# P's low halves on GpSimd, and another order at the end of an image, in a window-attention block

## The diff under test

P's low halves move from DVE to POOL, where each row's pair stands between the normalisation and the split of the input; the maximum's subtraction on DVE now waits for the low half of the row before. At the end of an image, P's high half and transposition for the next image's first row are done at once and not in its second step. Of the convolution, two steps (three in the last image) stand before the last attention, and the next image's first V is split around that attention; the convolution's banks change so that V's banks are free for it. In the first image the attention stands before the first group of taps, and ACT normalises the first half of an input ahead of P's high half. POOL clears five eighths of the tap matrices (three before), half of it before it merges the filters, and DVE one eighth (three before). 28 idle transposes precede the first product, 20 before.

```diff
     TAP_GROUPS = -(-T // WB)
-    WARM_UP = 20
+    WARM_UP = 28
...
-        CONVB = (QKB, SB, VB, QKB, SB, VB, OB, SB)
+        CONVB, CONVB_LAST = (QKB, SB, QKB, SB, OB, QKB, OB, SB), (QKB, SB, VB, QKB, SB, VB, OB, SB)
         CTB = (OB, QKB)
-        LAST_V = max(n for n, bank in enumerate(CONVB) if bank == VB)
+        def conv_banks(i):
+            return CONVB if i + 1 < B else CONVB_LAST
...
-        DVE_CLEARS, ACT_CLEARS = 3 * (TAP_WORDS // 8), 2 * (TAP_WORDS // 8)
+        DVE_CLEARS, ACT_CLEARS = TAP_WORDS // 8, 2 * (TAP_WORDS // 8)
         CLEAR = TAP_WORDS // 16
...
-        CONV_BEFORE, CONV_BEFORE_LAST = 3, 3
+        CONV_BEFORE, CONV_BEFORE_LAST = 2, 3
         LOAD_ROWS, STORE_ROWS = range(2, 2 + EARLY), range(2 + EARLY, 2 + EARLY + KC)
...
                     sp.wait_ge(p_lo, i * R2 + 2 * r + b + 1)
-                    if r:
+                    if r or i:
                         sp.wait_ge(pv_done, i * R1 + r)
...
                         spread_k(i, r)
-                    turn_p(i, r - 1)
+                    if i == 0 or r > 1:
+                        turn_p(i, r - 1)
                 if i + 1 < B:
...
                         store(i, kc, 0, HALF)
+                    turn_p(i, N1)
...
+            def clear_taps(lo, hi):
+                for at in range(lo, hi, CLEAR):
+                    m = nc.gpsimd.memset(taps_f32[:, at:min(at + CLEAR, hi)], 0.0)
+                m.then_inc(taps_zero, 1)
+            half_way = DVE_CLEARS + ACT_CLEARS + 4 * CLEAR
+            pool.wait_ge(bn_ready, 1)
+            clear_taps(DVE_CLEARS + ACT_CLEARS, half_way)
             merge_taps()
-            pool.wait_ge(bn_ready, 1)
-            for lo in range(DVE_CLEARS + ACT_CLEARS, TAP_WORDS, CLEAR):
-                m = nc.gpsimd.memset(taps_f32[:, lo:min(lo + CLEAR, TAP_WORDS)], 0.0)
-            m.then_inc(taps_zero, 1)
+            clear_taps(half_way, TAP_WORDS)
...
+            def p_low(i, r):
+                for b in range(2):
+                    pool.wait_ge(p_hi, i * R2 + 2 * r + b + 1)
+                    nc.gpsimd.tensor_tensor(p_split(1, b), Pw[:, b], p_split(0, b), ALU.subtract).then_inc(p_lo, 1)
             def xc_low(i, r):
...
             normalise_p(0, 0)
+            p_low(0, 0)
             split_xn(0, 2)
...
                     normalise_p(i, r)
+                    p_low(i, r)
                     if ahead or r + 2 < N1:
...
                     normalise_p(i, N1)
+                    p_low(i, N1)
                     split_xn(i, N1 + 2)
...
                 pe.wait_ge(xn_lo, i * R1 + r + 1)
-                if r == N1:
-                    pe.wait_ge((conv_read, conv_read_b)[b], i * CSTEPS + LAST_V + 1)
-                else:
-                    pe.wait_ge(qk_lo, i * R4 + 4 * r + b + 1)
+                pe.wait_ge(qk_lo, i * R4 + 4 * r + b + 1 + (KC if r == N1 else 0))
                 bank = (VB if r == N1 else QKB) + b
...
             def convolve_bank(i, s, b):
-                first = CONVB[s]
+                banks = conv_banks(i)
+                first = banks[s]
                 if s == 0 and b == 0:
...
-                before = max((n for n in range(s) if CONVB[n] == first), default=None)
+                before = max((n for n in range(s) if banks[n] == first), default=None)
                 if before is not None:
...
                         project_qk(i, r, (0, 1))
+                    if r >= 2:
+                        attend(i, r - 2)
                     for g in taps_here[0:1]:
                         build_taps(r, g)
-                    if r >= 2:
-                        attend(i, r - 2)
                     if r < N1 or ahead:
...
                         convolve(i, range(before))
-                attend(i, N1 - 1)
-                convolve(i, range(before, CSTEPS))
                 if ahead:
                     project_v(i, N1, 0)
-                transpose_conv(i, 0)
+                attend(i, N1 - 1)
                 if ahead:
                     project_v(i, N1, 1)
+                convolve(i, range(before, CSTEPS))
+                transpose_conv(i, 0)
                 transpose_conv(i, 1)
...
                         act.wait_ge(taps_zero, 4)
+                    if r < N1 and (ahead or r + 2 < N1):
+                        normalise(i, r + 2, (0,))
+                    if i == 0 or r > 1:
+                        p_high(i, r - 1)
                     for g in taps_here[0:1]:
                         read_taps(g)
-                    if not taps_here and r < N1 and (ahead or r + 2 < N1):
-                        normalise(i, r + 2, (0,))
-                    p_high(i, r - 1)
                     if r < N1 or ahead:
...
                         v_high(i, r, (0,))
-                        if taps_here and (ahead or r + 2 < N1):
-                            normalise(i, r + 2, (0,))
                         v_high(i, r, (1,))
...
                         exponentials(i, N1, (SHIFT_ROWS.index(r - 1),))
+                if ahead:
+                    p_high(i, N1)
...
             nc.vector.tensor_tensor(vare, var, consts[:, 0], ALU.add).then_inc(var_ready, 1)
-            nc.vector.memset(taps_f32[:, 0:DVE_CLEARS // 3], 0.0).then_inc(taps_zero, 1)
+            nc.vector.memset(taps_f32[:, 0:DVE_CLEARS], 0.0).then_inc(taps_zero, 1)
             dve.wait_ge(root_ready, 1)
...
             nc.vector.tensor_tensor(bias, beta, tmp, ALU.subtract).then_inc(bn_ready, 1)
-            nc.vector.memset(taps_f32[:, DVE_CLEARS // 3:DVE_CLEARS], 0.0).then_inc(taps_zero, 1)
...
                     dve.wait_ge(max_ready, n)
+                    if r or i:
+                        dve.wait_ge(p_lo, n - 2)
                     nc.vector.tensor_tensor(Pw[:, b], S[:, b], mx[:, b].unsqueeze(2).broadcast_to([P, N2, T]),
...
-            def p_low(i, r):
-                for b in range(2):
-                    dve.wait_ge(p_hi, i * R2 + 2 * r + b + 1)
-                    nc.vector.tensor_tensor(p_split(1, b), Pw[:, b], p_split(0, b), ALU.subtract).then_inc(p_lo, 1)
             def read_conv(i, s):
...
                 dve.wait_ge(conv_done, i * C2 + 2 * s + 2)
-                dst, src = conv_part(s, 1)
+                dst, src = conv_part(i, s, 1)
                 nc.vector.tensor_scalar(dst, src, 1.0 / (UP * UP_OUT), None, ALU.mult).then_inc(conv_read_b, 1)
...
                         read_taps(g)
-                    p_low(i, r - 1)
                     if r < N1 or ahead:
```

More of the change, by code:

```diff
@@ L275, in p_split, with conv_part @@
             return ph[:, b, u, :, :, :, 0:T].rearrange("p r o e k -> p (r o e) k")
-        def conv_part(s, b):
+        def conv_part(i, s, b):
             cps = slice((2 * s + b) * CB, (2 * s + b + 1) * CB)
-            return conv[:, :, :, cps], ps[0:T2, CONVB[s] + b].rearrange("p (n h x y) -> p h x n y", n=CB, h=2, y=YW // 2)
+            return conv[:, :, :, cps], ps[0:T2, conv_banks(i)[s] + b].rearrange("p (n h x y) -> p h x n y", n=CB, h=2, y=YW // 2)
         def tap_part(g, u, e):
@@ L787, in read_conv @@
                 act.wait_ge(conv_done, i * C2 + 2 * s + 1)
-                nc.scalar.mul(*conv_part(s, 0), 1.0 / (UP * UP_OUT)).then_inc(conv_read, 1)
+                nc.scalar.mul(*conv_part(i, s, 0), 1.0 / (UP * UP_OUT)).then_inc(conv_read, 1)
             def xc_high(i, r):
```

## The program it belongs to

```python
shortcut = x                                            # (32, 256, 56, 56) f32
x = batchnorm(x)                                        # stored mean and variance
xw = windows of 7 x 7                                   # (32*64, 256, 7, 7): 49 tokens each
q, k = einsum('oc,bchw->bohw', w_qk, xw)                # 4 heads of 64
v = einsum('oc,bchw->bohw', w_v, xw)
attn = softmax(einsum('bnqd,bnkd->bnqk', q, k) / 8)
x_spa = einsum('bnqk,bnkd->bnqd', attn, vh)
c3, c5, c7 = depthwise 3x3, 5x5, 7x7 convolutions of v  # inside a window
xc = x_spa * attn_w + c3 * c3_w + c5 * c5_w + c7 * c7_w + v
return shortcut + einsum('oc,bchw->bohw', w_proj, windows put back(xc))
```

## Where the time went without the edit

| quantity | value |
|---|---|
| time, median of 3 runs (lowest, highest) | 553.78 us (550.28, 574.82) |
| the profiled execution's own time; its span on the slowest core | 552.85 us; 551.1 us |
| spans of the 8 cores | 542.9 to 551.1 us |
| mean granted TensorE clock of that core (others 0.967 to 0.983 of full speed) | 0.967 |
| PE busy | 483.9 us (88%) |
| PEld busy | 374.8 us (68%) |
| DVE busy | 441.2 us (80%) |
| ACT busy | 325.4 us (59%) |
| POOL busy | 211.6 us (38%) |
| chain that ended last: DVE, PE, ACT, issue | 52%, 28%, 7%, 6% |

### Profiler output for the unedited kernel

The page is one execution under the profiler, slowest core; times in us unless marked ns, Lnnn a source line. Parts: engine busy times, 40 slices in busy tenths (PEclk is TensorE's granted clock), DMA queues, the critical chain, the costliest instruction groups (busy, mean ns, idle before and its releaser), DMA issues.

```text
span 551.1 us, 23928 instructions; the slowest of 8 cores (542.9 to 551.1 us)
## 1 busy us (share of the span) xinstructions
PE 483.9 (88%) x10842; PEld 374.8 (68%) x10842; DVE 441.2 (80%) x738; ACT 325.4 (59%) x582; POOL 211.6 (38%) x208
## 2 busy tenths in 40 slices
PE   4978888879988999998998999998998899986993
PEld 3656666669756677777855677777875667766871
DVE  7699999954896999973796999992698699973594
ACT  7778888834526777753534777773443567653330
POOL 6634433330543534540442453451344335511130
PEclk9999999998999999998999999997999899998998
DMA  6645463472035786664035767646015544763007
GB/s 180 165 98 120 108 104 81 98 105 86 1 118 95 133 135 159 147 124 119 2 118 69 129 124 143 187 93 165 4 57 102 89 80 71 173 152 42 1 1 234
DMA packets 104630, 58.01 MB, mean 105 GB/s; under 512 B 71248, under 2 KB 100048, under 8 KB 104528
## 3 DMA queue, kind: packets, MB, share of 16 engines
q1 hardware_dynamic: 104528, 56.47, 48.0%
HBM read 13.99 MB, written 12.85 MB: 49 GB/s over the span
## 4 chain that ended last, share of the span: by engine, by line
DVE 52%; PE 28%; ACT 7%; issue 6%; DMA 4%; POOL 1%; SPq 0%; ACTq 0%; DVEq 0%
DVE ph L963 14%; PE ps L612 7%; DVE xb L996 6%; DVE Pn L949 6%; PE ps L521 6%; PE ps L539 5%; DVE mx L947 5%; DVE vc L904 4%; PE ps L653 4%; DVE q L904 4%; DMA pt<-ph 4%; DVE taps L1002 4%; DVE O L981 3%; PE ps L631 2%; ACT k L753 2%
## 5 line engine op out<-in xcount | busy, mean ns | idle before, releaser
L521 PE MATMUL ps<-xn,wqk 128*128 128x392 f16 x768 | 143.5, 337 | 2.0 <-DVE wqk L904 2.0
L450 POOL TENSOR_TENSOR Pn<-Pn,rs 128x392 f32<-128x392 f32 x64 | 53.3, 852 | 196.3 <-DVE rs L958 196.3
L521 PEld LDWEIGHTS ps<-xn,wqk 128*128 128x128 f16 x768 | 70.0, 97 | 55.6 <-issue 5.4
L963 DVE TENSOR_TENSOR ph<-Pn,ph 128x392 f16<-128x392 f32 x64 | 86.1, 1379 | 12.6 <-ACT ph L776 12.4
L539 PEld LDWEIGHTS ps<-wv,xn 128*64 128x64 f16 x3072 | 87.0, 110 | 9.0 <-issue 7.9
L539 PE MATMUL ps<-wv,xn 128*64 128x128 f16 x3072 | 92.8, 220 | 0.3 <-issue 0.3
L458 POOL TENSOR_TENSOR xc<-O,xc 128x392 f16<-128x392 f32 x47 | 43.3, 934 | 125.3 <-ACT xc L797 125.3
L653 PE MATMUL ps<-xc,wp 128*128 128x392 f16 x384 | 68.9, 329 | 6.3 <-DVE xb L996 5.8
L768 ACT ACTIVATE Pn<-Pn 128x392 f32<-128x392 f32 x64 | 33.9, 530 | 65.9 <-DVE Pn L949 65.9
L742 ACT ACTIVATE xf<-xb,bna 128x392 f32<-128x392 f32 x64 | 69.8, 1099 | 0.0
L564 PE MATMUL ps<-kd,q 128*64 128x98 f16 x1536 | 42.0, 208 | 27.2 <-DVE q L904 10.2
(11 more groups left out here) (74 smaller groups left out, 629.4 us busy)
## 6 DMA issues: line engine op xcount, KB each, us to landing
kd<-k SPq DMA_DIRECT2D x64, 196.0 KB, 3.1
out_x<-xb SPq DMA_DIRECT2D x12, 784.0 KB, 5.4
xb<-in_x SPq DMA_DIRECT2D x8, 784.0 KB, 7.9
xb<-in_x SPq DMA_DIRECT2D x6, 448.0 KB, 4.2
xb<-in_x SPq DMA_DIRECT2D x6, 336.0 KB, 3.8
out_x<-xb SPq DMA_DIRECT2D x2, 980.0 KB, 5.7
xb<-in_x SPq DMA_DIRECT2D x2, 588.0 KB, 8.6
out_x<-xb SPq DMA_DIRECT2D x2, 588.0 KB, 5.8
```

The source lines that it names most:

```text
L450: nc.gpsimd.tensor_tensor(Pw[:, b], Pw[:, b], rs[:, b].unsqueeze(2).broadcast_to([P, N2, T]), ALU.mult).then_inc(p_ready, 1)
L521: m = nc.tensor.matmul(tokens(qk_parts(0, g)[1]), wqk[:, u, kc, h * P:(h + 1) * P], xn[:, v, r % 2, kc, :, 0:T], start=(n == 0 and kc == 0 ...
L963: nc.vector.tensor_tensor(p_split(1, b), Pw[:, b], p_split(0, b), ALU.subtract).then_inc(p_lo, 1)
```

## A guess before measuring

The prediction took DVE to hold up PE in the row steps. Some 8 us of q waits, 7 of taps and perhaps 2 at image ends, against 1 in three images, made 14 us off 553: 539 us, range 530 to 551.

## Timing with the edit

New time over old: 0.9893, so faster.

The changed kernel takes 545.97 us (median; 545.63 to 547.04). The kernel before took 552.91 us beside it; the ratio is 0.9893, 95% interval 0.9851 to 0.9936: 1.1% faster, about 6 us. The ratio leaves out one run of the kernel before, at 574.82 us, taken in a slower state of the chip. The profiled execution took 545.63 us, its slowest core 543.8 us (541.1 to 543.8 us on the cores of one die, 535.6 to 542.9 us on the other), at a granted clock of 0.980. DVE lost 81 us of work and POOL gained 53. From the page after: the busy times, then the chain that ended last by engine.

The account below looks back on a forecast made before the run.

Parts of the forecast that it names:

- first term: Row steps: with P's low halves off DVE, some 8 of PE's 10.2 us of waiting for q's low halves go.
- second term: First image: some 7 of the 10.0 us that PE waits for the taps DVE copies go.
- Ends of images: Convolution to next image: perhaps 2 us of waiting for transposed P go; an estimated 1 us comes in three images.
- The estimate of 1 us for each of the three transpositions: Convolution's first transposition, now directly after its last step, waits for its reading: 1 us in three images.
- The 2 us off the wait for the transposed P: Ends of images: low half ready a little earlier, so perhaps 2 of 11.9 us of waiting go.
- Start: Before the first products: clearing by POOL and the longer warm-up about cancel.
- The other side: Some 28 steps: POOL's late split ends each half a microsecond later, 14 us, about 567 us; slower by over 2%: 0.08.

## Afterwards

### Why the prediction was wrong

The main cause of the measured 1.1%: taking P's low halves from DVE did remove PE's waits for DVE (10.2 us for q's low halves and 9.9 for the taps, mean of eight cores), but about half of the first came back as a wait for k's DMA and most of the second as waits and stalls in the first image. The rows of images two to four shortened by 3.8 us and those of the first by 2.0, where 8 and 7 were forecast. With k's DMA left out of both kernels the same change shortens the later rows by 8.4 us, about the 8 booked for them (the scores of such kernels read an old k).

**The prediction's first term: of 10.2 us of waiting for DVE's q, 8 go.** The mechanism was right: this wait is zero after. The size was wrong, because this step took the name at a wait for all that was late. The scores need q's low half and k spread by a DMA; in a step of the second image before the change q was ready at 194.6 us and k landed at 194.7. Waits of the scores that the view gives no name, 5.6 us a core in images two to four before, grew to 10.7, and without k's DMA they are gone. What now closes the step is a loop: scores, DVE's maximum, subtraction and sum, k's low half behind them in DVE's queue, two DMAs of k (the second 4.3 us from issue to landing), scores. P's low half was never in that loop, as it stood behind k's in the queue. Without the DMA the changed kernel took 536.5 us, with it 546.0.

**The second term: of 10.0 us of waiting for DVE's taps, 7 go.** This was the worse step. The wait is gone, but the first image gained 2.0 us. PE waits 5.9 us a core for ACT's taps, and stalls 3.5 us in the middle of its own blocks (0.4 before). One step of the first image after the change, around PE's two groups of taps:

```profile
47.62 0.63 PE L518 MATMUL ps<-xc 49*49 49x128 f16 x16
...
48.84 0.95 ACT L789 CAST ph<-Pn 128x392 f16<-128x392 f32 x2
48.84 1.72 DVE L1013 CAST taps<-ps 49x512 f16<-49x512 f32 x2
...
49.67 1.64 ACT L815 CAST taps<-ps 49x512 f16<-49x512 f32 x2
...
51.61 0.64 PE L518 MATMUL ps<-xc 49*49 49x128 f16 x16 [1.21 <-ACT taps L815]
```

The second group is built in the banks of the first, which DVE reads only behind the softmax and ACT only behind P's high half. Giving half of ACT's reads to DVE moved the wait to DVE and left the first image at 91.8 us; putting ACT's reads ahead of P's high half made it 95.6. So neither fewer reads on ACT nor ACT's old order shortens it; that another order of both readers would is not shown.

**A part that the prediction passed over.** It spoke of P's low halves as the gain, and of ACT's and PE's new order in the first image not at all. Moved alone, the low halves took 555.1 us against 553.3 before (ratio 1.0035); the rest alone took 557.8 us (with DVE forming the low halves of an image's first row at the end of the image before). Each needs the other: without the move DVE still holds PE, and without ACT's new order (P's high half, on which POOL's low half waits, ahead of the reading of taps) the changed kernel loses 4.1 us in the first image. Moved alone, the low halves lost 4.6 us there, in two steps in which PE stalled in mid-block and then ran at a lower granted clock. The DMA records show what grew: PE went on 1.2 to 1.6 us after a packet of instructions had come, and this packet, begun 101 to 113 products ahead of the stall's place in the kernel before, began at most 52 ahead of it with them moved. Why it began later is open.

**Ends of images: 2 us go, 3 come.** The estimate of 1 us for each of the three transpositions that now follow the convolution directly was right: that wait grew from 0.9 to 3.5 us a core. The 2 us off the wait for the transposed P did not come: at the ends it was 8.6 us a core before and after. In all the ends cost 1.4 us, near the forecast 1, but by other terms too: the convolution's wait for ACT to read its banks fell from 2.8 to 0.7 us a core, stalls in its blocks grew from 0.6 to 2.0, and the projection waited 1.2 us for POOL's low halves, not at all before. That the sum was near is in part luck.

**Start: clearing by POOL and the longer warm-up about cancel.** The start gave 1.2 us. Before, the warm-up ended 2.0 us ahead of the first products, and these ran at a granted clock of 0.71, in part at the lower level of 1.2 GHz; with 28 transposes there is no pause, and they ran at 1.00 (2.4 GHz) and took 4.24 us instead of 5.88. PE's wait for POOL's first split grew from 0.1 to 0.8 us a core, though the split ended no later (median 20.8 us, 21.4 before): PE comes to it sooner. The windows view, before and then after (core, stretch, busy us of PE, PEld, DVE, ACT, POOL, granted clock, DMA share, GB/s):

```profile
12.20:18.10 5.90, 5.90 (x26) 2.97 (x26) 2.27 (x5) 3.08 (x5) 5.51 (x11) 0.71 0.24 72
```

```profile
11.33:15.60 4.27, 4.27 (x27) 2.45 (x26) 2.31 (x5) 2.26 (x5) 3.89 (x9) 1.00 0.45 137
```

**The other side.** The forecast's way to a slower kernel was that POOL's split would come too late in each step, at 14 us in all. In the row steps of images two to four that is 0.5 us a core after the change, so k hid it; with k's DMA left out it is 3.9 us, so it is the next limit.

### What to carry to other kernels

Where an instruction waits for several things, the view names one; before a gain is booked, read when the others were ready, DMA landings too, and book only up to the second. Ask whether the operation to be moved lies in the loop that closes a step at all, or behind the part of it in the same queue. Parts of a change that share a chain can each cost alone and gain together, so a part is to be judged with the order it needs.

### What the runs showed of the hardware

PE stalls in the middle of blocks in which the program waits for nothing, and at the same instruction on the cores where it stalls. After the change such stalls of the first image come 341, 969, 1096, 1220, 1848 and 1975 products from the start: from the second on one or five times 124 to 127 products apart. An example, V in the first image, whose second bank was part done:

```profile
64.63 2.37 PE L551 MATMUL ps<-wv,xn 128*64 128x128 f16 x78
...
68.74 0.69 PE L551 MATMUL ps<-wv,xn 128*64 128x128 f16 x18 [1.75 <-issue]
```

One product is a weight load and a matmul. The instruction queue moved 1.41 MB in 86 packets, 16 KB each, and 10,850 products over 86 packets are 126 a packet. In the DMA records each of the 33 stalls of over 0.2 us (eight cores) in the middle of a block of the changed kernel's first image ends 1.2 to 1.6 us after a packet of this queue; the one above ends at 68.74, its packet at 67.35. By these times PE waits there for instructions. The Trainium skill, Runtime: NRT & Kernel Launch, section Instruction fetch mechanics, says that instructions are refilled in blocks of 16 KiB, 256 of them, and that crossing one is mostly hidden. The spacing (two instructions a product) and the size of the packets agree with the block; hidden it was not here, with 3.5 us a core in the first image. No run changed the instruction stream alone to test it.

A stall can cost twice. With P's low halves moved alone, PE stopped for 1.50 us, and the granted clock of the next 3.7 us was 0.65 (mostly 1.2 GHz).

Before the change a subtraction for P's low half, with two inputs in SBUF, took DVE 0.56 us while POOL was idle, and 1.52 and 1.99 us, as a pair 3.42, while POOL split the input; on POOL it takes 0.91. With it gone from DVE, POOL's split of a low half fell from 1,769 to 1,630 ns. The Trainium skill, GPSIMD Engine Reference, section Specifications, says that POOL shares its SBUF interfaces with DVE and contends with, among others, DVE instructions of two SBUF inputs; both numbers agree.
